# A transformer tower on one core: two additions and a normalisation in another place of VectorE's order

## The chip, the core and the metric

One NeuronCore of a Trainium2 chip runs the whole program as one launch. Five engines have a queue each and work in the order written, held only by semaphores: TensorE (PE) multiplies and transposes into PSUM, VectorE (DVE), ScalarE (ACT) and GpSimd (POOL) work element by element on 128 partitions, SyncE (SP) issues DMAs. The metric is the device time of one execution in microseconds.

## What is computed

Sixteen inputs of 128 x 512 are cut into 1024 patches of 64 values. Each batch goes through one tower of embedding, attention per head without a softmax, and a mixture of 16 experts, of which two count:

```python
h = embed(x) + pos_embed                               # (16, 1024, 64)
a = layernorm(h)
k, v = head_norm(a, kln), head_norm(a, vln)            # 8 heads of 8
h = h + (a @ (k^T v / N) + a)                          # per head
x = layernorm(h)
w, e = softmax(top_k(x @ gate_w + gate_b, 2))
y = x + sum_j w_j * (relu(x @ w1[e_j] + b1) @ w2[e_j] + b2)
out = h + layernorm(y) * gamma + beta
```

All 16 experts are computed for every token; a gate of zero takes away those that don't count. Everything is fp32.

## The kernel before

A token's 64 values lie along the free axis: a batch is a tile of 128 partitions by 8 blocks of 64 (`T * C` = 512). The 16 experts of 128 hidden values are regrouped into 16 chunks, and the 1024 tokens into two tiles of 512, so the FFN of a batch is 32 pieces: `hidden` (L914, x @ w1 into one of five PSUM tiles `ps`), relu and gate, then `combine` (L925, @ w2 summed in `py`). Even pieces are gated by DVE straight from PSUM (L726), odd ones go through ACT's relu (L489) and POOL's product (L351). Piece g of `hidden` waits until piece g - 5 has been read out of its `ps`.

`pipeline` runs steps s = -3 to 17 on each engine, a step has four rounds, and a round has 8 pieces (a burst). Around the bursts of batch s each engine's `step` places, by hand, work of other batches: embedding and first statistics of batch s+3, attention and second normalisation of s+2, routing of s+1, the end of s-1 and s-2. The order of those calls inside `step` is the whole schedule.

What the change touches, round by round:

- Round 1. PE ends it with `embed_patches(s+3)` (L838) into the PSUM tile `pm`. POOL takes the routing's power (`exp_gap`, L326) and `times_gamma(s-2)` (L337).
- Round 2. DVE makes the attention matrix (L619, L627), runs its burst, makes the gates of batch s+1 (L695 to L715), then `add_position` (L550: h = `pm` + posb), the head sums and the centred heads `hc` (L554 to L571). PE, after its burst, turns `yt` of batch s-1 into the same `pm` (`tokens_again`, L941), for which the position must have been added; then it does the attention of s+2 (L872) and a block of `combine`. ACT scales the attention (L419), spreads the gates (L447) and squares `hc` (L388). POOL adds the attention to h (`add_attention`, L321), and then the residual of s-2 (L343).
- Round 3. DVE runs its burst, adds the FFN output (`add_ffn`, L762: `yc` = `pm` + xn), and takes the statistics of h2 (L633, L641), a reciprocal (L647) and the shift (L651). PE, after its burst, turns the spread gates into `pm` (L900), for which `yc` must have been read. ACT copies them (L454), takes a root (L435), squares the centred tokens (L393), normalises h2 into xn in eight instructions with a scale and a bias per token (`normalise_again`, L428), and does `square_last` (L465) and `root_last` (L472). POOL subtracts the mean (`center_tokens`, L315).
- Round 0 of the next step. ACT takes the first norm's roots (`roots`, L399, L402), then its relu burst, copies x (L442), does `scale_last` (L479) and copies `py` (L460). DVE runs its burst and does `invert_last` (L766) and the head norms (L591 to L607). PE turns xn (L881) and multiplies the heads (`gram`, L854).

The semaphores that the prediction speaks of:

```python
pe.wait_ge(h_ready, min(k + 5, B))      # tokens_again(k), k = s-1
wait(pe, yc_ready, k - 1)               # turn_gates(k, 0), k = s+1
wait(dve, yn_ready, k)                  # add_ffn(k)
```

## Time and profile before

| | |
|---|---|
| three runs | 789.57, 790.24, 791.96 us; median 790.24 |
| profiled execution | 790.08 us, span of its instructions 788.0, mean granted clock of PE 0.945 |
| PE busy | 651.1 us, 83% of the span |
| PE weight loads | 319.4 us, 41% |
| DVE, POOL, ACT busy | 452.4, 449.2, 397.6 us: 57%, 57%, 50% |
| DMA | 11.22 MB, 14 GB/s |

Busy shares are means over rounds with different limits. The waits are therefore read on the timeline of a single step, engine by engine: the number in brackets is how long the engine was idle before a row, and what released it. A row with xN holds N instructions, its start is the first one's. Ends of matmuls are modelled, so a matmul's start to the next one's start says more than its length. The granted clock is a share of 2.4 GHz.

### The profile page before, as it was taken

Reading aid. Unit: us, or ns where it says so; the run is one execution under the profiler, and the core shown is the slowest. Engines: PE = TensorE matmul, PEld = TensorE weight load, DVE = VectorE, ACT = ScalarE, POOL = GpSimd, SP = SyncE. Lnnn points to the kernel's source line nnn. Section 1 sums busy time; section 2 is a strip of 40 time slices with the busy share of each in tenths; the row PEclk is TensorE's granted clock in tenths of the full one; section 3 lists DMA queues with packets and bytes.
Section 4 is the critical chain, followed back from the end, with each engine's and each line's share of the span. In section 5 each row is a group of like instructions: output and inputs, shape, how many; then the busy total and the mean of one; then the engine's idle time right before and its main releaser. Section 6 shows DMA issues by size and latency. Waiting matters only on the chain.

```text
span 788.0 us, 10881 instructions
## 1 busy us (share of the span) xinstructions
PE 651.1 (83%) x3136; PEld 319.4 (41%) x3136; DVE 452.4 (57%) x1387; ACT 397.6 (50%) x1106; POOL 449.2 (57%) x364
## 2 busy tenths in 40 slices
PE   2469997978889787897978979788897878999994
PEld 2344353433444434343443434334444343444341
DVE  3686766556656557456565655566555574565431
ACT  1343634737356373644737437373553736575535
POOL 1217565555746466475555755557474564768664
PEclk9999999989989899998989989899898999999997
DMA  4000000000000000000000000000000000000000
GB/s 149 14 15 15 0 1 1 0 1 28 0 28 2 26 2 1 27 1 27 1 1 27 2 27 1 1 27 1 28 0 28 1 0 15 1 14 1 15 13 28
DMA packets 5868, 11.22 MB, mean 14 GB/s; under 512 B 1041, under 2 KB 1330, under 8 KB 5682
## 3 DMA queue, kind: packets, MB, share of 16 engines
q1 hardware_dynamic: 5426, 10.24, 3.9%
q8 instruction: 26, 0.43, 0.2%
q10 hardware_dynamic: 288, 0.25, 0.1%
q14 instruction: 32, 0.26, 0.1%
q0 software_dynamic: 96, 0.04, 0.0%
HBM read 6.33 MB, written 4.19 MB: 13 GB/s over the span
## 4 chain that ended last, share of the span: by engine, by line
PE 42%; issue 24%; POOL 18%; ACT 11%; DVE 5%; DMA 1%; POOLq 0%; ACTq 0%; DVEq 0%
PE ps L914 15%; PE py L925 14%; POOL hg L351 10%; ACT xn L428 5%; ACT sq L465 3%; PE pa L854 2%; POOL res L343 2%; PE pm L887 2%; POOL hcen L315 2%; POOL egap L326 2%; PE py L932 2%; PE pa L872 1%; POOL yg L337 1%; PE pm L881 1%; ACT rl L489 1%
## 5 line engine op out<-in xcount | busy, mean ns | idle before, releaser
L351 POOL TENSOR_TENSOR hg<-rl,gt 128x512 f32<-128x512 f32 x256 | 324.0, 1301 | 214.1 <-ACT rl L489 214.1
L726 DVE SCALAR_TENSOR_TENSOR hg<-ps,nb,gt 128x512 f32<-128x512 f32 x256 | 191.9, 751 | 207.0 <-PE ps L914 188.3
L489 ACT ACTIVATE rl<-ps,b1s 128x512 f32<-128x512 f32 x256 | 172.1, 685 | 207.0 <-PE ps L914 205.4
L914 PE MATMUL ps<-xs,w1f 64*128 64x512 f32 x1024 | 258.7, 614 | 21.6 <-ACT rl L489 21.1
L925 PE MATMUL py<-hg,w2s 128*64 128x512 f32 x1024 | 249.8, 627 | 0.0
L914 PEld LDWEIGHTS ps<-xs,w1f 64*128 64x128 f32 x1024 | 119.0, 186 | 138.8 <-issue 100.7
L925 PEld LDWEIGHTS py<-hg,w2s 128*64 128x64 f32 x1024 | 71.2, 144 | 132.6 <-issue 124.3
L321 POOL TENSOR_TENSOR h<-osc,h 128x512 f32<-128x512 f32 x16 | 20.4, 1273 | 93.8 <-ACT osc L419 93.8
L419 ACT ACTIVATE osc<-pa,rstd 128x64 f32<-128x64 f32 x128 | 28.0, 330 | 89.0 <-PE pa L872 89.0
L941 PE MATMUL pm<-fixed_sb,yt 128*128 128x128 f32 x64 | 15.2, 383 | 53.4 <-DVE h L550 52.7
L428 ACT ACTIVATE xn<-h,shift,rstd 128x64 f32<-128x64 f32 x128 | 43.9, 425 | 0.5 <-DVE shift L651 0.5
L941 PEld LDWEIGHTS pm<-fixed_sb,yt 128*128 128x128 f32 x64 | 10.0, 193 | 66.1 <-issue 64.5
L326 POOL TENSOR_TENSOR egap<-fixed_sb,gap 128x8 f32<-128x8 f32 x16 | 26.5, 1654 | 11.4 <-DVE gap L671 11.4
L479 ACT ACTIVATE yn<-yc,rstd 128x64 f32<-128x64 f32 x128 | 32.2, 339 | 0.5 <-DVE rstd L766 0.5
L465 ACT ACTIVATE sq<-yc 128x64 f32<-128x64 f32 x128 | 30.6, 241 | 1.9 <-DVE yc L762 1.9
L872 PE MATMUL pa<-am,ht 128*128 128x128 f32 x128 | 28.9, 402 | 2.3 <-DVE am L627 2.3
L615 DVE COPY maug<-pa 65x65 f32<-65x65 f32 x16 | 3.6, 223 | 45.9 <-PE pa L854 45.9
L872 PEld LDWEIGHTS pa<-am,ht 128*128 128x128 f32 x128 | 27.1, 312 | 3.4 <-DVE am L627 2.6
L900 PE MATMUL pm<-fixed_sb,spread 128*128 128x128 f32 x64 | 10.6, 289 | 20.7 <-DVE yc L762 18.0
L854 PE MATMUL pa<-naug 128*65 128x65 f32 x256 | 20.0, 236 | 8.0 <-DVE naug L607 8.0
L838 PE MATMUL pm<-wt,xin 128*128 128x128 f32 x128 | 20.6, 311 | 6.9 <-DMA wt<-in_tok_w 6.9
L337 POOL TENSOR_TENSOR yg<-yn,vectors_sb 128x512 f32<-128x512 f32 x16 | 20.4, 1276 | 8.2 <-ACT yn L479 8.2
(94 smaller groups left out, 674.5 us busy)
## 6 DMA issues: line engine op xcount, KB each, us to landing
xin<-in_patches SPq DMA_DIRECT2D x16, 256.0 KB, 2.7
out<-res SPq DMA_DIRECT2D x16, 256.0 KB, 2.0
w1f<-in_w SPq DMA_DIRECT2D x1, 1024.0 KB, 4.9
w2f<-in_w SPq DMA_DIRECT2D x1, 512.0 KB, 5.7
posb<-in_pos SPq DMA_DIRECT2D x1, 256.0 KB, 4.5
fixed_sb<-in_fixed ACTq DMA_DIRECT2D x1, 140.0 KB
vectors_sb<-in_vectors ACTq DMA_DIRECT2D x1, 104.0 KB, 3.8
wt<-in_tok_w POOLq DMA_DIRECT2D x2, 16.0 KB, 4.7
```

Of the source, the lines that this page charges most:

```text
L326: nc.gpsimd.tensor_tensor(egap[:, :], euler[:, :], gap[:, :], ALU.pow).then_inc(egap_ready, 1)
L337: nc.gpsimd.tensor_tensor(blocks(yg), blocks(yn), over_blocks(gam), ALU.mult).then_inc(yg_ready, 1)
L351: nc.gpsimd.tensor_tensor(hg[g % GRING][:, :], rl[n % RRING][:, :], gt[par][:, tile_of(q)], ALU.mult).then_inc(gated_pool, 1)
L428: last = nc.scalar.activation(xn[k % 3][:, block_of(t)], h2[:, block_of(t)], ACT.Identity, bias=shift2[:, t:t + 1], scale=rstd2[:, t:t + 1])
L465: last = nc.scalar.activation(sq3[:, block_of(t)], yc[:, block_of(t)], ACT.Square, accum_out=ss3[:, t:t + 1])
L479: last = nc.scalar.activation(yn[:, block_of(t)], yc[:, block_of(t)], ACT.Copy, scale=rstd3[:, t:t + 1])
L489: nc.scalar.activation(rl[n % RRING][:, :], ps[g % SRING][:, :], ACT.Relu, bias=b1s[:, c:c + 1]).then_inc(relu_done, 1)
L726: nc.vector.scalar_tensor_tensor(hg[g % GRING][:, :], ps[g % SRING][:, :], nb1[:, c:c + 1], gt[par][:, tile_of(q)], ALU.max, ALU.mult).the ...
L854: last = nc.tensor.matmul(pa[0:C + 1, 0:C + 1], naug[:, t, :], naug[:, t, :], start=(t == 0), stop=(t == T - 1))
L872: last = nc.tensor.matmul(pa[:, j * P:(j + 1) * P], ht[:, j * P:(j + 1) * P], am[:, :], start=True, stop=True)
L914: nc.tensor.matmul(ps[g % SRING][:, :], w1f[rows, c * P:(c + 1) * P], xs[par][rows, :], start=True, stop=True).then_inc(s_done, 1)
L925: last = nc.tensor.matmul(py[tile * C:(tile + 1) * C, :], w2s[:, c * C:(c + 1) * C], hg[(g + tile) % GRING][:, :], start=c == 0, stop=c == ...
```

## The change

Five things are written in another place, and one moves to another engine. On DVE `add_position` (round 2) and `add_ffn` (round 3) stand ahead of the round's gate burst, and `invert_last` in round 1. The second normalisation is DVE's: eight TENSOR_SCALAR that subtract the mean and multiply by the reciprocal deviation in place of one instruction for the shift, and ACT's eight are gone. ACT does `square_last`, `root_last` and `scale_last` in round 1, a step later than the squares stood, and `roots` behind the relu burst of round 0. POOL does `times_gamma` in round 2 and `add_residual` in round 3. Of the diff, only the declarations of the tile `shift2` and its semaphore are left out.

```diff
@@ -363,14 +362,14 @@
                         add_beta(s + 1)
                     if r == 1 and has(s + 1):
                         exp_gap(s + 1)
-                    if r == 1 and has(s - 2):
-                        times_gamma(s - 2)
                     if r == 2 and has(s + 2):
                         add_attention(s + 2, par)
                     if r == 2 and has(s - 2):
-                        add_residual(s - 2)
+                        times_gamma(s - 2)
                     if r == 3 and has(s + 3):
                         center_tokens(s + 3, 1 - par)
+                    if r == 3 and has(s - 2):
+                        add_residual(s - 2)
 
             pipeline(pool, step)
 
@@ -420,15 +419,6 @@
                                                 scale=rstd1[par][:, t:t + 1])
                 last.then_inc(osc_ready, 1)
 
-            def normalise_again(k):
-                act.wait_ge(shift2_ready, k + 1)
-                wait(act, yc_ready, k - 2)
-                wait(act, x_turned, k - 2)
-                for t in range(T):
-                    last = nc.scalar.activation(xn[k % 3][:, block_of(t)], h2[:, block_of(t)], ACT.Identity,
-                                                bias=shift2[:, t:t + 1], scale=rstd2[:, t:t + 1])
-                last.then_inc(xn_ready, 1)
-
             def root_again(k):
                 act.wait_ge(stats_ready, k + 1)
                 wait(act, rstd2_ready, k)
@@ -495,19 +485,21 @@
 
             def step(s, par):
                 for r in range(ROUNDS):
+                    if has(s):
+                        relu_burst(s, r)
                     if r == 0 and has(s + 2):
                         roots(s + 2)
-                    if has(s):
-                        relu_burst(s, r)
                     if r == 0 and has(s + 1):
                         copy_x(s + 1, 1 - par)
-                    if r == 0 and has(s - 2):
-                        scale_last(s - 2)
                     if r == 0 and has(s - 1):
                         copy_y(s - 1)
                     if r == 1 and has(s + 2):
                         copy_t(s + 2)
                         copy_ht(s + 2)
+                    if r == 1 and has(s - 2):
+                        square_last(s - 2)
+                        root_last(s - 2)
+                        scale_last(s - 2)
                     if r == 2 and has(s + 2):
                         scale_attention(s + 2, par)
                     if r == 2 and has(s + 1):
@@ -521,11 +513,6 @@
                         root_again(s + 2)
                     if r == 3 and has(s + 3):
                         square_tokens(s + 3)
-                    if r == 3 and has(s + 2):
-                        normalise_again(s + 2)
-                    if r == 3 and has(s - 1):
-                        square_last(s - 1)
-                        root_last(s - 1)
 
             pipeline(act, step)
 
@@ -635,7 +622,7 @@
 
             def aggregate(k):
                 dve.wait_ge(halves_ready, 2 * k + 2)
-                wait(dve, shift2_ready, k)
+                wait(dve, xn_ready, k)
                 wait(dve, std2_ready, k)
                 for t in range(T):
                     last = nc.vector.bn_aggr(stats2[:, t, :], halves[:, t, :])
@@ -646,10 +633,14 @@
                 wait(dve, xn_ready, k)
                 nc.vector.reciprocal(rstd2[:, :], std2[:, :]).then_inc(rstd2_ready, 1)
 
-            def shift_again(k):
+            def normalise_again(k):
                 dve.wait_ge(rstd2_ready, k + 1)
-                nc.vector.scalar_tensor_tensor(shift2[:, :], stats2[:, :, 0], -1.0, rstd2[:, :], ALU.mult,
-                                               ALU.mult).then_inc(shift2_ready, 1)
+                wait(dve, yc_ready, k - 2)
+                wait(dve, x_turned, k - 2)
+                for t in range(T):
+                    last = nc.vector.tensor_scalar(xn[k % 3][:, block_of(t)], h2[:, block_of(t)],
+                                                   stats2[:, t, 0:1], rstd2[:, t:t + 1], ALU.subtract, ALU.mult)
+                last.then_inc(xn_ready, 1)
 
             def experts(buf):
                 return buf[:, :].rearrange("p (t e) -> p t e", e=NE)
@@ -778,10 +769,12 @@
                     if r == 2 and has(s + 2):
                         attention_matrix(s + 2)
                         add_identity(s + 2)
+                    if r == 2 and has(s + 3):
+                        add_position(s + 3, 1 - par)
+                    if r == 3 and has(s - 1):
+                        add_ffn(s - 1)
                     if has(s):
                         gate_burst(s, par, r)
-                    if r == 0 and has(s - 2):
-                        invert_last(s - 2)
                     if r == 0 and has(s + 2):
                         token_scale(s + 2, par)
                         head_denominators(s + 2)
@@ -795,6 +788,8 @@
                         top_places(s + 1)
                         places_as_floats(s + 1)
                         mark_experts(s + 1)
+                    if r == 1 and has(s - 2):
+                        invert_last(s - 2)
                     if r == 1 and s == -1:
                         out_bias()
                     if r == 2 and has(s + 1):
@@ -804,15 +799,12 @@
                         weigh_marks(s + 1)
                         sum_gates(s + 1)
                     if r == 2 and has(s + 3):
-                        add_position(s + 3, 1 - par)
                         head_sums(s + 3, 1 - par)
                         token_sums(s + 3)
                         token_mean(s + 3)
                         center_heads(s + 3, 1 - par)
                     if r == 2 and s == -2:
                         centre_out_weights()
-                    if r == 3 and has(s - 1):
-                        add_ffn(s - 1)
                     if r == 3 and has(s + 2):
                         statistics(s + 2, 0)
                         statistics(s + 2, 1)
@@ -821,7 +813,7 @@
                         head_squares(s + 3)
                     if r == 3 and has(s + 2):
                         scale_again(s + 2)
-                        shift_again(s + 2)
+                        normalise_again(s + 2)
                     if r == 3 and has(s + 3):
                         token_squares(s + 3)
 
```

DVE in round 2, from the second attention matrix on; before:

```order
L627 TENSOR_TENSOR am<-am,fixed_sb 128x128
L726 SCALAR_TENSOR_TENSOR hg<-ps,nb,gt 128x512 x4
L695 TENSOR_SCALAR gden<-egap 128x8
L699 RECIPROCAL wt<-gden 128x8
L703 TENSOR_TENSOR wt<-egap,wt 128x8
L708 TENSOR_TENSOR gat<-hit,wt 128x128
L709 TENSOR_TENSOR gat<-hit,wt 128x128
L715 TENSOR_TENSOR gates<-gat 128x128
L550 TENSOR_TENSOR h<-pm,posb 128x512
L554 TENSOR_REDUCE hsum<-h 128x64
```

and now:

```order
L614 TENSOR_TENSOR am<-am,fixed_sb 128x128
L537 TENSOR_TENSOR h<-pm,posb 128x512
L717 SCALAR_TENSOR_TENSOR hg<-ps,nb,gt 128x512 x4
L686 TENSOR_SCALAR gden<-egap 128x8
L690 RECIPROCAL wt<-gden 128x8
L694 TENSOR_TENSOR wt<-egap,wt 128x8
L699 TENSOR_TENSOR gat<-hit,wt 128x128
L700 TENSOR_TENSOR gat<-hit,wt 128x128
L706 TENSOR_TENSOR gates<-gat 128x128
L541 TENSOR_REDUCE hsum<-h 128x64
```

The row `h<-pm,posb` has come from behind the gates of the next batch to ahead of the burst `hg<-ps,nb,gt`; the head sums that read it (L541 in the changed file's lines) stay behind the gates.

DVE from `hc`, the last work of round 2, to round 0's burst; before:

```order
L571 TENSOR_TENSOR hc<-h,hmean 128x512
L726 SCALAR_TENSOR_TENSOR hg<-ps,nb,gt 128x512 x4
L762 TENSOR_TENSOR yc<-pm,xn 128x512
L633 BN_STATS halves<-h 128x6 x8
L641 BN_AGGR stats<-halves 128x2 x8
L578 TENSOR_REDUCE hss<-sq 128x64
L647 RECIPROCAL rstd<-std 128x8
L651 SCALAR_TENSOR_TENSOR shift<-stats,rstd 128x8
L583 TENSOR_REDUCE ss<-sqt 128x8
L726 SCALAR_TENSOR_TENSOR hg<-ps,nb,gt 128x512 x4
```

and now:

```order
L558 TENSOR_TENSOR hc<-h,hmean 128x512
L753 TENSOR_TENSOR yc<-pm,xn 128x512
L717 SCALAR_TENSOR_TENSOR hg<-ps,nb,gt 128x512 x4
L620 BN_STATS halves<-h 128x6 x8
L628 BN_AGGR stats<-halves 128x2 x8
L565 TENSOR_REDUCE hss<-sq 128x64
L634 RECIPROCAL rstd<-std 128x8
L641 TENSOR_SCALAR xn<-h,stats,rstd 128x64 x8
L570 TENSOR_REDUCE ss<-sqt 128x8
L717 SCALAR_TENSOR_TENSOR hg<-ps,nb,gt 128x512 x4
```

`yc<-pm,xn` stands ahead of the first burst, and `shift` has become the eight `xn`, ahead of the token sums and of the second burst.

ACT from the copies of the spread gates at the end of round 3; before:

```order
L454 ACTIVATE gt<-pm 128x512
L454 ACTIVATE gt<-pa 128x512
L435 ACTIVATE std<-stats,epsc 128x8
L393 ACTIVATE sqt<-hcen 128x512
L428 ACTIVATE xn<-h,shift,rstd 128x64 x8
L465 ACTIVATE sq,ss<-yc 128x64 x8
L472 ACTIVATE std<-ss,epsc 128x8
L399 ACTIVATE std<-ss,epsc 128x8
L402 ACTIVATE hstd<-hss 128x64
L489 ACTIVATE rl<-ps,b1s 128x512 x4
L442 ACTIVATE xs<-pm 128x512
L479 ACTIVATE yn<-yc,rstd 128x64 x8
```

and now, from the same place:

```order
L444 ACTIVATE gt<-pm 128x512
L444 ACTIVATE gt<-pa 128x512
L425 ACTIVATE std<-stats,epsc 128x8
L392 ACTIVATE sqt<-hcen 128x512
L479 ACTIVATE rl<-ps,b1s 128x512 x4
L398 ACTIVATE std<-ss,epsc 128x8
L401 ACTIVATE hstd<-hss 128x64
L432 ACTIVATE xs<-pm 128x512
L450 ACTIVATE yt<-py 128x512
L479 ACTIVATE rl<-ps,b1s 128x512 x4
L411 ACTIVATE tm<-pa 65x64
L407 ACTIVATE ht<-pm 128x512
```

`xn` is gone, `sq,ss` and the root after it are no longer ahead of the burst (they follow the row `ht`, with `yn` behind them), and the two roots `std` and `hstd` come after the burst.

## Rows read from the trace of the kernel before

**Rows 1.** Busy time by stage (step, rounds 1, 2): PE, PEld, DVE, ACT, POOL; clock.
```profile
283.16:330.95 47.79, 40.57 (x198) 19.75 (x196) 27.74 (x86) 24.67 (x70) 27.87 (x22) 0.93 0.04 11
295.02:305.36 10.34, 10.34 (x54) 5.11 (x53) 7.08 (x36) 3.46 (x6) 7.82 (x6) 1.00 0.01 2
305.36:321.15 15.79, 11.40 (x46) 5.79 (x45) 8.24 (x16) 5.96 (x14) 7.45 (x6) 0.78 0.00 0
```

**Rows 2.** The waits: who waited for whom, us in total, times, longest.
```profile
PE pm L941 <- DVE h L550: 52.7, 12, 4.4
PE ps L914 <- ACT rl L489: 21.1, 15, 1.6
```

**Rows 3.** Timeline, PE, rounds 2, 3 and 0: start, us, engine, line, op.
```profile
305.36 3.95 PE L914 MATMUL ps<-xs,w1f 64*128 64x512 f32 x16
...
313.70 1.09 PE L941 MATMUL pm<-fixed_sb,yt 128*128 128x128 f32 x4 [4.39 <-DVE h L550]
...
321.15 3.95 PE L914 MATMUL ps<-xs,w1f 64*128 64x512 f32 x16
326.38 0.63 PE L900 MATMUL pm<-fixed_sb,spread 128*128 128x128 f32 x4 [1.28 <-DVE yc L762]
...
330.95 3.09 PE L914 MATMUL ps<-xs,w1f 64*128 64x512 f32 x12
...
336.65 0.66 PE L881 MATMUL pm<-fixed_sb,xn 128*128 128x128 f32 x4
```

**Rows 4.** Timeline, DVE, rounds 2 and 3 of the same step.
```profile
312.87 0.68 DVE L550 TENSOR_TENSOR h<-pm,posb 128x512 f32<-128x512 f32 x1
...
314.67 0.69 DVE L571 TENSOR_TENSOR hc<-h,hmean 128x512 f32<-128x512 f32 x1
322.31 3.33 DVE L726 SCALAR_TENSOR_TENSOR hg<-ps,nb,gt 128x512 f32<-128x512 f32 x4 [6.95 <-PE ps L914]
...
328.64 0.46 DVE L651 SCALAR_TENSOR_TENSOR shift<-stats,rstd 128x8 f32<-128x8 f32 x1
```

**Rows 5.** Timeline, ACT and POOL, round 3 and the next round 0.
```profile
334.88 2.61 ACT L489 ACTIVATE rl<-ps,b1s 128x512 f32<-128x512 f32 x4
...
323.12 4.96 POOL L351 TENSOR_TENSOR hg<-rl,gt 128x512 f32<-128x512 f32 x4 [2.26 <-ACT rl L489]
328.03 1.05 POOL L315 TENSOR_TENSOR hcen<-h,nmean 128x512 f32<-128x512 f32 x1
```

**Rows 6.** Timeline, PE, DVE and POOL, round 2 of step 13.
```profile
686.70 3.95 PE L914 MATMUL ps<-xs,w1f 64*128 64x512 f32 x16
690.58 0.66 PE L941 MATMUL pm<-fixed_sb,yt 128*128 128x128 f32 x4
...
695.64 3.95 PE L914 MATMUL ps<-xs,w1f 64*128 64x512 f32 x16
...
694.02 1.39 DVE L715 TENSOR_TENSOR gates<-gat 128x128 f32<-128x128 f32 x1
...
693.99 1.27 POOL L321 TENSOR_TENSOR h<-osc,h 128x512 f32<-128x512 f32 x1 [0.35 <-ACT osc L419]
695.22 1.32 POOL L343 TENSOR_TENSOR res<-yg,hb 128x512 f32<-128x512 f32 x1
```

**Rows 7.** Timeline, DVE and POOL, ahead of the first step.
```profile
15.90 0.27 DVE L541 TENSOR_SCALAR kvaug<-fixed_sb,kwv 64x128 f32<-64x128 f32 x1
16.10 0.24 DVE L544 TENSOR_SCALAR kvaug<-fixed_sb,kwv 64x64 f32<-64x64 f32 x1
...
25.83 1.16 DVE L740 TENSOR_SCALAR nb<-b1s 128x16 f32<-128x16 f32 x1
...
25.69 1.27 POOL L321 TENSOR_TENSOR h<-osc,h 128x512 f32<-128x512 f32 x1 [13.22 <-ACT osc L419]
```

**Rows 8.** Timeline, DVE and ACT, end of the program.
```profile
777.50 0.69 DVE L762 TENSOR_TENSOR yc<-pm,xn 128x512 f32<-128x512 f32 x1 [4.65 <-PE pm L941]
...
780.85 2.02 ACT L479 ACTIVATE yn<-yc,rstd 128x64 f32<-128x64 f32 x8 [0.27 <-DVE rstd L766]
```

More of the change, by code:

```diff
@@ L149, in tower @@
         rstd2 = sb("rstd2", [P, T])
-        shift2 = sb("shift2", [P, T])
         xn = [sb(f"xn{i}", [P, T * C]) for i in range(3)]
@@ L210, in tower @@
             sem(x) for x in ("attended", "osc_ready", "h2_ready", "halves_ready", "stats_ready"))
-        std2_ready, rstd2_ready, shift2_ready, xn_ready, hb_ready = (
-            sem(x) for x in ("std2_ready", "rstd2_ready", "shift2_ready", "xn_ready", "hb_ready"))
+        std2_ready, rstd2_ready, xn_ready, hb_ready = (
+            sem(x) for x in ("std2_ready", "rstd2_ready", "xn_ready", "hb_ready"))
         x_turned, xs_ready = sem("x_turned"), sem("xs_ready")
```

## The prediction

> **What bounds the kernel now.** I read the views in this order: the waits, TensorE's (PE's) timeline of one step, the busy time by stage, and then the timelines of the engines that PE waits for. A step is one batch of the FFN's 32 chunks in four rounds; steps 2 to 12 repeat, so one of them, from 283.16 to 330.95, stands for all: 47.79 us [rows 1]. No engine is full in it: PE is the one whose order of work sets its length, and it stands still at three places.
>
> Round 2 [rows 1 to 3]: after its eight first-layer chunks (from 305.36) PE has to turn y back into `pm` (L941), and waits 4.39 us until VectorE (DVE) has added the position to the patch embedding of batch s+3 that still lies in `pm` (L550, at 312.87 [rows 4]). This wait stands there 12 times, 52.7 us in all. The embedding was PE's last work before 305.36, but DVE's queue has the gate burst and the routing weights of batch s+1 first. What PE does next is slow too: the granted clock over the round is 0.78, the time between the two levels of 1.2 and 2.4 GHz after the idle stretch, where round 1 has 1.00. The round takes 321.15 - 305.36 = 15.79 us.
>
> Round 3 [rows 3]: PE waits 1.28 us for the FFN sum `yc` (L762), which DVE makes after its gate burst; from 321.15 to 326.38 is 5.23 us where an undisturbed burst takes 690.58 - 686.70 = 3.88 [rows 6]: 1.35 lost.
>
> Round 0 [rows 2, 3, 5]: the burst takes 336.65 - 330.95 = 5.70 us, 1.82 too much. ScalarE (ACT) comes to its relu only at 334.88, behind the second normalisation, eight squares with sums and three roots, and the ring of five PSUM tiles is full.
>
> **What the change takes away.** In round 2 `add_position` moves ahead of the gate burst. The trace holds a round 2 with the same PE work and no such wait, in step 13, where batch s+3 doesn't exist: 695.64 - 686.70 = 8.94 us [rows 6], at full clock. Worth 15.79 - 8.94 = 6.85. The added wait of DVE for `embedded` stands just before the gate burst. The embedding is PE's last work of round 1, the first `ps` comes 322.31 - 321.15 = 1.16 us after a burst's start [rows 3, 4], and an addition of 0.68 that starts within 0.1 us fits with 0.4 to spare; without that cover it would cost up to 0.7. Behind it is queued the gating, for which PE's ring waits.
>
> In round 3 `add_ffn` moves ahead of the gate burst: the 1.35 goes. In round 0 ACT loses the normalisation, the squares and a root ahead of the burst, and the other two roots go behind it: the 1.82 goes. The three together are **10.02 us of 47.79**.
>
> The squares, the root and `scale_last` now stand in ACT's round 1, where ACT is busy 3.46 of 10.34 us [rows 1]. At the end of the program the squares, the root and DVE's reciprocal take 780.85 - 777.50 - 0.69 = 2.66 and the scaling 2.02 [rows 8]: 4.7, so 8.2 of 10.34, and relu is wanted only 1.2 into round 2. I cost them at nothing; without that room relu of round 2 would start late, by up to the 2.02 of the scaling. GpSimd (POOL) does gamma in round 2 and the residual in round 3. That moves the store on SP, and the patch load queued behind it, by some 10 us; the load still has most of two rounds before the embedding that reads it, so nothing. Swapping ACT's roots behind relu puts std later by a burst, but the Gram product that needs it comes after 5 us more of PE work.
>
> **What it gives back.** DVE gets eight TENSOR_SCALAR for the one small instruction it loses, and POOL shares something with DVE: at 25.83 a TENSOR_SCALAR of 128x16 took 1.16 us, until POOL's addition (25.69, 1.27 us) was over, while one of 64x128 took 0.27 with POOL idle [rows 7]. In step 13 `gates` at 694.02 took 1.39 us, because POOL's addition had begun 0.03 us before [rows 6]. So a DVE instruction of these kinds waits for the POOL instruction that is running.
> The Trainium skill speaks against this change here: SBUF — State Buffer, "SBUF: two separate sides", has a port pair that is locked for a whole instruction between GpSimd and a DVE instruction with two SBUF inputs or in a two-port mode, and VectorE: DVE Perf Modes, "Mode 2×_2P", counts fp32 tensor_scalar from SBUF to SBUF among the latter. The 1.16 of 25.83 agrees. By the rule the second term below can't be 0, and the best case would be 680 and not 666; by the rows it can, since the form with two scalars per partition met no running POOL in this trace.
>
> Round 3. In step 13 `gates` ended at 695.41, 8.71 us after the round's start [rows 6]; the head sums to `hc` are 314.67 + 0.69 - 312.87 - 0.72 = 1.77 more [rows 4]. In this stretch POOL now runs gamma (as 695.22, to 9.84 on this scale), which holds hmean some 0.2 us; then `add_ffn`, about 0.6 net. That is 11.2 to 11.3, where the gate burst could start at 8.94 + 1.16 = 10.10. The sixth chunk needs the first one's PSUM tile, so PE loses what DVE is late: **about 1.1**. Bounds: 0 (POOL's additions fall beside) and 2.4 (one more POOL instruction).
>
> Round 0. Take G as the start of round 3's gate burst on DVE. The row that answers to the normalisation, shift2 at 328.64, comes 6.33 after 322.31 [rows 4], 5.7 without the `yc` addition between. POOL's burst ends 328.08 - 322.31 = 5.8 after G [rows 4, 5], and `center_tokens` (1.05) and now `add_residual` (1.27) follow it. The first TENSOR_SCALAR gets in at about G + 6.8, POOL takes the next turn to 8.05, and the other seven run. Their pace: L541 to L544 is 0.20 us for 128 elements [rows 7], for 64 elements 0.13 to 0.17, so 1.05 for seven: G + 9.1, and token_squares (0.69, less overlap) to 9.75. PE's next round 0 begins 330.95 - 1.35 - 322.31 = 7.29 after G, and wants DVE 1.16 later, at 8.45: **1.3 late**. Bounds: 0, if no TENSOR_SCALAR waits (as L541), and 4.0, if POOL gets a turn after nearly every one: PE, held at its sixth chunk, leaves POOL two chunks to gate in round 0, half of 4.96, from 7.29 + 323.12 - 321.15 = 9.26 after G, and 9.26 + 2.5 + 0.7 - 8.45 is 4.0.
>
> **The sum.** 10.02 - 1.1 - 1.3 = 7.6 us a step, 12 steps (1 to 12): 91.2. At the edges, estimated with the same rows: the first normalisation, alone on its chain, about 2 us sooner; step 0 about 1; step 13 0.5 + 1.35; step 14 about 1.6, together 6.5 gained. The end loses: batch 14's squares and scaling now stand behind the last copy of y on ACT, and `add_ffn` of batch 15 must not overwrite `yc` before. From the addition at 777.50 to the end of the scaling at 782.87 is 5.37 [rows 8]; without the addition, 4.6 after the copy, which ends 0.7 before 777.50: 3.9 lost. So 788.0 - 91.2 - 6.5 + 3.9 = 694.2 us of span; the profiled execution had 790.08 for a span of 788.0, 0.16 under the median of 790.24: **696 us**.
>
> **The rivals.**
> *POOL hardly disturbs.* Both returned terms near 0: 10.0 a step, 120, and step 13 full: about 666. For it: 0.03 us decided in step 13, and some DVE instructions beside a running POOL show no delay. Against: the 1.16 at 25.83. With one of the two terms gone, 680.
> *Ping-pong.* The normalisation meets POOL again in round 0's chunks, and hc meets one more instruction in round 3: 1.27 each, 2.5 a step more, 30: 726; at both bounds (2.7 + 1.3 a step, 48) 744. For it: POOL's next chunk at G + 9.26 comes hardly after the last TENSOR_SCALAR at 9.1. Against: that one has its turn if it merely waits before POOL does.
> *The wait stays under another name.* L941 also needs y copied, and the attention after it `am` and `ht`. Round 2 would keep most of its 6.85: about 775. Against: ACT copies y in round 0, and step 13, which has the same conditions, shows none of these waits [rows 6].
> *Slower than before.* The mechanism is the shared access alone: 18 DVE instructions a step (eight TENSOR_SCALAR, ten that have two inputs or are small TENSOR_SCALAR) can each wait a POOL instruction of 1.27 on PE's path. It decides from 10.0 / 1.27 = 8 that do so beyond today's; with ten it is 12 x (12.7 - 10.0) = 32 more, about 822. Against: POOL has 22 instructions a step [rows 1], most of them beside PSUM-fed gating on DVE, and the bounds above stop at five.
>
> **How the numbers follow.** Forecast (683 to 706): 0.50. POOL hardly disturbs (662 to 683): 0.22. Ping-pong (706 to 750): 0.22. Wait under another name (750 to 785): 0.03. Slower: 0.02; no difference: 0.01. A measurement of this kernel can tell about 0.3%, 2.4 us, from no change. The range, 668 to 724, reaches into both neighbours; it leaves out a few hundredths of the first, about 0.1 of the second, and the last three. Faster 0.97, same 0.01, slower 0.02.
>
> **What would show it.** Round 2 of a repeated step at 8.9 us with granted clock 1.00 and no wait of L941 for h; no wait of L900 for `yc`; relu of round 0 about 1.2 us after the burst begins. TENSOR_SCALAR of `xn`: the first and the second far over 0.3 us, the rest near it; DVE's first gate 1.1 late in round 3 and 1.3 in round 0, and PE waiting there for DVE's gate. The prediction is wrong if the eight run at an even pace beside POOL (666 to 680), or if a third or fourth of them waits (726).

## The result, and the profile after

The changed kernel takes **697.69 us** (median of four runs, 696.86 to 698.45) against 789.93 of the kernel before on the same chip: ratio 0.883, 95% interval 0.881 to 0.885. The forecast was 696, range 668 to 724. The profiled execution took 698.41 us, its span 696.2.

Busy time by stage for a repeated step and its rounds 0, 1, 2, 3 (window and its length, then PE, PEld, DVE, ACT, POOL with the number of their instructions, then the granted clock, the DMA share and GB/s) answers to [rows 1]:

```profile
293.20:333.21 40.01, 39.53 (x198) 18.22 (x196) 31.77 (x94) 22.52 (x62) 28.04 (x23) 1.00 0.04 15
293.20:304.42 11.22, 10.90 (x62) 5.12 (x60) 7.15 (x15) 4.30 (x9) 7.45 (x6) 1.00 0.15 48
304.42:314.76 10.34, 10.34 (x54) 5.10 (x53) 7.28 (x37) 7.71 (x31) 6.57 (x5) 1.00 0.00 1
314.76:323.70 8.94, 8.94 (x45) 4.35 (x45) 7.94 (x12) 4.71 (x13) 6.61 (x6) 1.00 0.01 3
323.70:333.21 9.51, 9.35 (x42) 3.65 (x40) 9.41 (x31) 5.80 (x10) 7.41 (x7) 1.00 0.00 1
```

The step is 7.78 us shorter (47.79 to 40.01): round 2 by 6.85 (15.79 to 8.94, clock 0.78 to 1.00), round 3 by 0.29 (9.80 to 9.51), round 0 by 0.64 (11.86 to 11.22). DVE is busy for 9.41 of round 3's 9.51 us. The waits of [rows 2] are gone; what PE waits for now is DVE's gating (us in total, times, longest; first row PE itself, second its weight loads):

```profile
PE ps L906 <- DVE hg L717: 6.0, 23, 0.6
PEld ps L906 <- DVE hg L717: 36.1, 52, 1.4
```

PE's timeline, rounds 2, 3 and 0, beside [rows 3]:

```profile
314.76 3.95 PE L906 MATMUL ps<-xs,w1f 64*128 64x512 f32 x16
318.64 0.66 PE L933 MATMUL pm<-fixed_sb,yt 128*128 128x128 f32 x4
...
323.70 2.84 PE L906 MATMUL ps<-xs,w1f 64*128 64x512 f32 x10
326.70 1.98 PE L906 MATMUL ps<-xs,w1f 64*128 64x512 f32 x6 [0.16 <-DVE hg L717]
328.61 0.66 PE L892 MATMUL pm<-fixed_sb,spread 128*128 128x128 f32 x4
...
333.21 2.84 PE L906 MATMUL ps<-xs,w1f 64*128 64x512 f32 x10
336.38 1.98 PE L906 MATMUL ps<-xs,w1f 64*128 64x512 f32 x6 [0.33 <-DVE hg L717]
338.30 0.66 PE L873 MATMUL pm<-fixed_sb,xn 128*128 128x128 f32 x4
```

Round 2's burst and the turn of y behind it run through. The bursts of rounds 3 and 0 take 4.91 and 5.09 us where 3.88 is undisturbed: 1.03 and 1.21 lost. The bracket shows only a part of that (0.16, 0.33), as the matmuls ahead are stretched too; the distance between the rows tells it.

DVE in the same stretch (its two L717 rows are the gate bursts of rounds 2 and 3), then the first three of the eight normalising instructions by themselves:

```profile
314.87 0.69 DVE L537 TENSOR_TENSOR h<-pm,posb 128x512 f32<-128x512 f32 x1 [0.33 <-PE pm L830]
315.92 3.33 DVE L717 SCALAR_TENSOR_TENSOR hg<-ps,nb,gt 128x512 f32<-128x512 f32 x4 [0.36 <-PE ps L906]
...
320.59 1.25 DVE L699 TENSOR_TENSOR gat<-hit,wt 128x128 f32<-128x128 f32 x1
...
322.07 1.39 DVE L706 TENSOR_TENSOR gates<-gat 128x128 f32<-128x128 f32 x1
...
324.24 0.42 DVE L547 TENSOR_SCALAR hmean<-hsum 128x64 f32<-128x64 f32 x1
...
325.90 2.75 DVE L717 SCALAR_TENSOR_TENSOR hg<-ps,nb,gt 128x512 f32<-128x512 f32 x4
...
331.06 4.02 DVE L641 TENSOR_SCALAR xn<-h,stats,rstd 128x64 f32<-128x64 f32 x8
```

```profile
331.06 0.68 DVE L641 TENSOR_SCALAR xn<-h,stats,rstd 128x64 f32<-128x64 f32 x1
...
331.66 1.08 DVE L641 TENSOR_SCALAR xn<-h,stats,rstd 128x64 f32<-128x64 f32 x1
...
332.66 1.31 DVE L641 TENSOR_SCALAR xn<-h,stats,rstd 128x64 f32<-128x64 f32 x1
```

And POOL:

```profile
316.73 4.96 POOL L350 TENSOR_TENSOR hg<-rl,gt 128x512 f32<-128x512 f32 x4 [3.76 <-ACT rl L479]
322.06 1.27 POOL L320 TENSOR_TENSOR h<-osc,h 128x512 f32<-128x512 f32 x1 [0.36 <-ACT osc L418]
323.28 1.33 POOL L336 TENSOR_TENSOR yg<-yn,vectors_sb 128x512 f32<-128x512 f32 x1
326.70 4.98 POOL L350 TENSOR_TENSOR hg<-rl,gt 128x512 f32<-128x512 f32 x4 [2.10 <-ACT rl L479]
331.63 1.06 POOL L314 TENSOR_TENSOR hcen<-h,nmean 128x512 f32<-128x512 f32 x1
332.63 1.28 POOL L342 TENSOR_TENSOR res<-yg,hb 128x512 f32<-128x512 f32 x1
```

Read the two together by their ends. `gates` starts 0.01 us behind POOL's L320 and ends 0.13 behind it. Three normalising instructions end 0.06, 0.05 and 0.06 behind a POOL instruction each: the last gate (331.68), `center_tokens` (332.69), `add_residual` (333.91). The other five take 0.30 each, one every 0.22. The eight take 4.02 us; ahead of the first step, with POOL idle, 1.87:

```profile
31.33 1.87 DVE L641 TENSOR_SCALAR xn<-h,stats,rstd 128x64 f32<-128x64 f32 x8
```

A wait of the same kind stands ahead of `gates`: `gat` (L699) takes 1.25 us, where its twin L700 takes 0.28, and ends 0.15 behind POOL's last gate of round 2 (321.69). The kernel before has this one too (1.24 us at 311.19), so it is no cost of the change, but it is part of what makes DVE late in round 3.

At the end of the program, ACT and DVE (beside [rows 8]); the first row is the copy of y in the kernel before:

```profile
776.16 0.60 ACT L460 ACTIVATE yt<-py 128x512 f32<-128x512 f32 x1 [1.25 <-PE py L925]
...
680.40 0.60 ACT L450 ACTIVATE yt<-py 128x512 f32<-128x512 f32 x1 [6.34 <-PE py L917]
...
683.52 2.03 ACT L469 ACTIVATE yn<-yc,rstd 128x64 f32<-128x64 f32 x8 [0.27 <-DVE rstd L757]
685.68 0.69 DVE L753 TENSOR_TENSOR yc<-pm,xn 128x512 f32<-128x512 f32 x1 [2.20 <-ACT yn L469]
```

The last `add_ffn` comes 5.28 us after the copy of y starts; in the kernel before that was 776.16 to 777.50, 1.34.

### The profile page after: what moved, and what is told of

Same layout as the page of the kernel before. It is cut to its first block, busy times and chain, and to the rows that moved or that the text cites. A ratio compares the mean times of both kernels' runs of the same rounds, so it can differ in the third digit from the quotient of the medians.

```text
span 696.2 us, 10865 instructions
## 1 busy us (share of the span) xinstructions
PE 642.0 (92%) x3136; PEld 304.0 (44%) x3136; DVE 508.6 (73%) x1499; ACT 362.3 (52%) x978; POOL 451.4 (65%) x364
## 2 busy tenths in 40 slices
DMA packets 5868, 11.22 MB, mean 16 GB/s; under 512 B 1041, under 2 KB 1330, under 8 KB 5682
## 4 chain that ended last, share of the span: by engine, by line
PE 61%; DVE 25%; issue 10%; POOL 2%; ACT 1%; DMA 1%; POOLq 0%; DVEq 0%; ACTq 0%
PE ps L906 26%; PE py L917 20%; DVE xn L641 5%; DVE hg L717 5%; PE pa L846 3%; PE pm L830 2%; PE pm L879 2%; DVE gates L706 2%; PE py L924 2%; DVE halves L620 2%; DVE wt L694 1%; PE pm L873 1%; PE pm L839 1%; DVE hsum L541 1%; DVE stats L628 1%
## 5 line engine op out<-in xcount | busy, mean ns | idle before, releaser
L350 POOL TENSOR_TENSOR hg<-rl,gt 128x512 f32<-128x512 f32 x256 | 319.7, 1281 | 186.6 <-ACT rl L479 186.5
L906 PE MATMUL ps<-xs,w1f 64*128 64x512 f32 x1024 | 277.6, 616 | 6.0 <-DVE hg L717 6.0
L917 PE MATMUL py<-hg,w2s 128*64 128x512 f32 x1024 | 236.3, 598 | 0.0
L717 DVE SCALAR_TENSOR_TENSOR hg<-ps,nb,gt 128x512 f32<-128x512 f32 x256 | 185.5, 748 | 47.0 <-PE ps L906 35.1
L641 DVE TENSOR_SCALAR xn<-h,stats,rstd 128x64 f32<-128x64 f32 x128 | 57.0, 517 | 0.6
L320 POOL TENSOR_TENSOR h<-osc,h 128x512 f32<-128x512 f32 x16 | 20.4, 1272 | 25.9 <-ACT osc L418 25.9
L450 ACT ACTIVATE yt<-py 128x512 f32<-128x512 f32 x16 | 9.6, 598 | 46.9 <-PE py L917 46.9
L437 ACT ACTIVATE spread<-gates 128x1024 f32<-128x1024 f32 x16 | 17.0, 1061 | 26.0 <-DVE gates L706 26.0
L330 POOL TENSOR_TENSOR hb<-h,vectors_sb 128x512 f32<-128x512 f32 x16 | 26.1, 1633 | 0.0
L455 ACT ACTIVATION_READ_ACCUMULATOR sq<-yc 128x1 f32 x128 | 24.9, 195 | 0.0
L392 ACT ACTIVATE sqt<-hcen 128x512 f32<-128x512 f32 x16 | 10.1, 630 | 26.7 <-POOL hcen L314 26.7
```

What stands on the lines that cost most here:

```text
L350: nc.gpsimd.tensor_tensor(hg[g % GRING][:, :], rl[n % RRING][:, :], gt[par][:, tile_of(q)], ALU.mult).then_inc(gated_pool, 1)
L455: last = nc.scalar.activation(sq3[:, block_of(t)], yc[:, block_of(t)], ACT.Square, accum_out=ss3[:, t:t + 1])
L641: last = nc.vector.tensor_scalar(xn[k % 3][:, block_of(t)], h2[:, block_of(t)], stats2[:, t, 0:1], rstd2[:, t:t + 1], ALU.subtract, ALU.mult)
L717: nc.vector.scalar_tensor_tensor(hg[g % GRING][:, :], ps[g % SRING][:, :], nb1[:, c:c + 1], gt[par][:, tile_of(q)], ALU.max, ALU.mult).the ...
L906: nc.tensor.matmul(ps[g % SRING][:, :], w1f[rows, c * P:(c + 1) * P], xs[par][rows, :], start=True, stop=True).then_inc(s_done, 1)
L917: last = nc.tensor.matmul(py[tile * C:(tile + 1) * C, :], w2s[:, c * C:(c + 1) * C], hg[(g + tile) % GRING][:, :], start=c == 0, stop=c == ...
```

## The experiments

Of each edit the lines that move work are shown; "..." stands for lines in between, and the buffers, waits and semaphores that go with a longer edit are not shown.

### One part alone, or one part undone

**e1**, the kernel before with `add_position` alone moved:

```
                     add_identity(s + 2)
+                if r == 2 and has(s + 3):
+                    add_position(s + 3, 1 - par)
                 if has(s):
                     gate_burst(s, par, r)
```

> The kernel before with one edit: add_position ahead of round 2's gate burst. Theory (the position addition alone opens round 2): round 2 falls from 15.79 to 8.94 us, L941 no longer waits for h; round 3 keeps its wait for yc and gets about 0.5 more, because the head sums now run into it (10.3), round 0 stays at 11.86. A repeated step of 41.4 us, time about 714 us (708 to 722). Rival (the wait only changes its name, all parts are needed together): round 2 stays above 14 us and the time above 770.

Measured: 730.66 us, ratio 0.926 (0.923 to 0.929). Faster, but 17 us short of the theory. Round 2 did become 8.94. ACT's relu and PE's burst of a round 0 (the last row is from another step), then the busy time by stage of these two rounds 0 (columns as above):

```profile
308.84 1.82 ACT L489 ACTIVATE rl<-ps,b1s 128x512 f32<-128x512 f32 x3
...
304.29 3.09 PE L915 MATMUL ps<-xs,w1f 64*128 64x512 f32 x12
309.56 1.46 PE L915 MATMUL ps<-xs,w1f 64*128 64x512 f32 x4 [2.18 <-ACT rl L489]
...
396.70 1.13 PE L915 MATMUL ps<-xs,w1f 64*128 64x512 f32 x4 [2.18 <-ACT rl L489]
```

```profile
391.43:403.91 12.48, 10.30 (x62) 5.00 (x60) 5.47 (x10) 10.01 (x40) 6.64 (x5) 1.00 0.00 1
304.29:318.36 14.07, 11.89 (x62) 5.47 (x61) 5.13 (x10) 10.13 (x40) 6.64 (x5) 0.88 0.01 2
```

Relu came 4.55 us after the burst's start, where in the kernel before it was 3.93 [rows 5]. Round 0 is 12.48 or 14.07 instead of 11.86. Steps of 41.96 and some 43.6 us mostly take turns: both kinds have the same 2.18 us wait, in the longer one the granted clock then is 0.88. What I had left out: with round 2 short, POOL's `add_attention` comes just when DVE sums the gates. `gates` in the kernel before, then in e1, with POOL's addition:

```profile
312.66 0.29 DVE L715 TENSOR_TENSOR gates<-gat 128x128 f32<-128x128 f32 x1
...
292.46 1.39 DVE L715 TENSOR_TENSOR gates<-gat 128x128 f32<-128x128 f32 x1
...
292.44 1.26 POOL L321 TENSOR_TENSOR h<-osc,h 128x512 f32<-128x512 f32 x1 [0.36 <-ACT osc L419]
```

So `spread` (ACT, behind the late `gates`) and the head squares run into round 3, relu and POOL's gating there are 1 us late, and `center_tokens`, which ACT needs before it comes to round 0, with them.

**e12** tests that account: e1, but `add_attention` on POOL waits for the routing weights too, and `add_residual` follows gamma in round 1.

```
                 pool.wait_ge(osc_ready, k + 1)
+                wait(pool, gates_ready, min(k, B))
...
                     times_gamma(s - 2)
+                    add_residual(s - 2)
                 if r == 2 and has(s + 2):
                     add_attention(s + 2, par)
-                if r == 2 and has(s - 2):
-                    add_residual(s - 2)
```

> e1 (position alone moved, 730.7) with GpSimd kept off the routing weights: add_attention waits for the weights of batch s+1, and the residual follows gamma in round 1. In e1 round 0 was 14.07 instead of 11.86. Its trace has gates held by add_attention, so that spread and the head squares run to 296.4 on ScalarE and relu of round 3 starts 1.1 late, GpSimd's gating 1.0 late, center_tokens ends at 303.05, and ScalarE comes to relu of round 0 4.55 us after the burst's start instead of 3.93. Theory (that chain): relu of round 3 and all behind it come 0.7 to 0.9 sooner, the burst of round 0 is 5.7 to 6.0 instead of 6.66, the step 42.0 to 42.8 instead of 43.59: 714 us (708 to 722). Rival (ScalarE's own queue is too long with the shorter round 2, GpSimd has no part in it): 728 to 733.

Measured: 712.22 us, 0.901 (0.896 to 0.905). Round 0's burst took 5.90 us. In nine of the eleven steps 2 to 12 the step is 41.15, shorter than written, with round 0 at clock 1.00; steps 2 and 5 take 42.7 and 42.8, and the granted clock in their rounds 0 is 0.87 and 0.88. So POOL's place was the cause of most of that loss: 0.8 us of it in every step, and more where the clock no longer fell. The two edits on POOL were not tried apart. Why the clock fell in five of these eleven steps of e1, and in two here, stays open.

**e2**, the changed kernel with `add_position` back behind the routing weights:

```
-                if r == 2 and has(s + 3):
-                    add_position(s + 3, 1 - par)
...
                 if r == 2 and has(s + 3):
+                    add_position(s + 3, 1 - par)
                     head_sums(s + 3, 1 - par)
```

> The changed kernel with add_position back behind the gates of round 2. Theory: round 2 is 15.8 us again with the 4.4 us wait and the lower clock, but round 3 loses its 1.0 of lateness, since DVE has time for hc in the wait: a step of 40.0 + 6.85 - 1.0 = 45.9, time about 768 (762 to 775). Rival (the terms simply add, the lateness of round 3 has nothing to do with the shorter round 2): 698 + 12 x 6.85 = 780.

Measured: 767.33 us, 0.972 (0.970 to 0.975), as expected. The wait of PE for h is back, 12 times, 52.8 us, and round 3's burst is 3.88 again: its lateness came with the shorter round 2, and the terms don't simply add. All other parts together are worth 22 us without this one; this one alone was worth 59; together they give 92.

**e3**, the changed kernel with `add_ffn` back behind round 3's gating, and PE's turn of y held until the `yc` of the batch before is written (only the last batch needs that):

```
-                if r == 3 and has(s - 1):
-                    add_ffn(s - 1)
                 if has(s):
                     gate_burst(s, par, r)
...
+                if r == 3 and has(s - 1):
+                    add_ffn(s - 1)
                 if r == 3 and has(s + 2):
                     statistics(s + 2, 0)
```

> The changed kernel with add_ffn back behind round 3's gate burst (with a wait of PE for yc that only the last batch needs). Theory (DVE is now full in rounds 2 and 3, so what the addition does not delay before the burst it delays behind it): the wait for yc returns (1.3), the gate burst of round 3 is 0.6 less late, that of round 0 about 0.6 less late too: about 698 (691 to 705). Rival (the 1.35 of the prediction's second term is a gain of its own): 714.

Measured: 702.71 us, 0.890 (0.888 to 0.893). The wait for `yc` of 1.25 us is back (at 330.85). But the burst ahead of it is less late, so that round 3 is 10.20 us instead of 9.51, and round 0 gets 0.5 back: a step is only 0.2 longer, and steps 13 and 14 lose 2 us together. This part is worth 5 us, not the 16 of its wait.

**e4**, the changed kernel with the second normalisation back on ACT, behind the centred squares, and the small shift on DVE instead:

```
-                    normalise_again(s + 2)
+                    shift_again(s + 2)
...
                     square_tokens(s + 3)
+                if r == 3 and has(s + 2):
+                    normalise_again(s + 2)
```

> The changed kernel with the second normalisation back on ACT, as eight instructions behind square_tokens, and the one small shift on DVE; the squares and roots stay where the change puts them. Theory (the port shared with POOL costs the eight TENSOR_SCALAR 2.1 of their 4.0 us and makes round 0's gate burst 1.2 late): DVE is on time in round 0, ACT's relu comes about 1.7 late, of which the ring hides 0.9: 0.7 to 0.8 lost in place of 1.2, time about 692 (687 to 697). Rival (moving the normalisation off ACT is a gain of its own, as part of the 1.82): 1.8 lost in round 0, 705.

Measured: 688.73 us, 0.873 (0.871 to 0.875), step 39.40. So one part of the change, the normalisation on DVE, costs about 9 us here.

**e5**, the changed kernel with last squares, root, scaling and reciprocal back in rounds 3 and 0:

```
-                if r == 1 and has(s - 2):
-                    square_last(s - 2)
-                    root_last(s - 2)
-                    scale_last(s - 2)
...
                     square_tokens(s + 3)
+                if r == 3 and has(s - 1):
+                    square_last(s - 1)
+                    root_last(s - 1)
```

> The changed kernel with the last squares and their root back at the end of ScalarE's round 3 (batch s-1), the last scaling and VectorE's reciprocal back in round 0; the two front roots stay behind relu. In the changed kernel relu of round 0 starts at 334.42, 1.2 us after the burst, and VectorE's first gate at 335.59, 1.22 late; ScalarE's square of the centred tokens ends at 333.35. Eight squares (1.93) and a root (0.3) put behind it end at about 335.4, so relu would be about 1.0 late. Theory: PE already loses 1.2 there to VectorE, and both latenesses lie beside each other, so the step stays near 40.0 (40.0 to 40.4), while the tail gets its 3.9 us back: 695 us (691 to 700). Rival: the two add, or relu is as late as in the kernel before (1.82): a step of 41.0 or more, 706 to 716.

Measured: 692.11 us, 0.875 (0.872 to 0.878). The step is 40.01 as in the changed kernel, relu of round 0 is 1.07 late and nothing of it is seen; the last `add_ffn` comes 1.34 us after the copy again. This part of the change, too, costs (3.9 us, at the end) and gives nothing back in the steps. Of the 5.6 us between the two kernels another 1.8 lie ahead of step 0, which starts at 51.03 here and at 52.81 in the changed kernel; e8 and e9, with the same code up to there, differ as much (51.07 and 52.89), so they are not this edit's.

### Where POOL stands in the way

**e6**, the changed kernel with `add_residual` a step later, behind `add_beta` (with a fifth `hb` buffer, and the store a step later):

```
                     add_beta(s + 1)
+                if r == 0 and has(s - 3):
+                    add_residual(s - 3)
...
-                if r == 3 and has(s - 2):
-                    add_residual(s - 2)
```

> The changed kernel with GpSimd's add_residual moved out of round 3, into the next step's round 0 behind add_beta (five hb buffers, one more turn of the pipeline, the store one step later and behind the next patch load). The normalisation on VectorE is then followed round by center_tokens alone on GpSimd. Theory (a VectorE normalise instruction waits until the running GpSimd instruction ends): the third waiting normalise, 1.31 us, goes; of the 1.22 by which VectorE's gate is late in round 0, 1.0 to 1.28 goes, the step is 38.8 to 39.1 instead of 40.0, and the time 685 us (681 to 689). Rival (VectorE simply has eight instructions too many, and GpSimd is not what delays them): the step stays at 40.0, 696 to 700. Round 3 keeps its burst of 4.9 in both.

Measured: 686.2 us, 0.868 (0.864 to 0.872), step 39.00. In its trace (DVE, POOL, then PE's burst of round 0)

```profile
325.40 3.00 DVE L641 TENSOR_SCALAR xn<-h,stats,rstd 128x64 f32<-128x64 f32 x8
...
325.98 1.04 POOL L314 TENSOR_TENSOR hcen<-h,nmean 128x512 f32<-128x512 f32 x1
...
327.56 4.13 PE L906 MATMUL ps<-xs,w1f 64*128 64x512 f32 x16
```

the eight take 3.00 instead of 4.02, and of the 1.21 us 0.19 is left (PE's row is 4.13 long, an undisturbed one 3.95). No work was taken from DVE: POOL's instruction was what DVE waited for.

**e7**, the changed kernel where `add_attention` waits for the routing weights (the line shown at e12):

> The changed kernel, GpSimd's add_attention waits also for the routing weights of batch s+1, so that `gates` (1.39 us in the changed kernel, the first two weighings take 0.28 when nothing is in their way) can't meet it. Gamma stays behind it. Theory (VectorE and GpSimd take turns at the end of each other's instructions): the cost is only moved on. `gates` is 1.1 shorter, but hmean then meets add_attention and the next small instruction or hc meets gamma: hc ends between 0.3 before and 0.6 after where it did, round 3's burst stays at 4.5 to 5.5, time 694 to 706. Rival (it was `gates` alone): the 1.03 us of round 3 goes whole, burst 3.9, time 686 (683 to 690).

Measured: 698.88 us, 0.884 (0.881 to 0.887), no gain. DVE and POOL:

```profile
319.14 0.29 DVE L707 TENSOR_TENSOR gates<-gat 128x128 f32<-128x128 f32 x1
319.35 0.68 DVE L542 TENSOR_REDUCE hsum<-h 128x64 f32<-128x512 f32 x1
...
320.20 0.69 DVE L548 TENSOR_SCALAR hmean<-hsum 128x64 f32<-128x64 f32 x1
320.81 1.28 DVE L554 TENSOR_SCALAR nmean<-sum 128x8 f32<-128x8 f32 x1
...
319.57 1.27 POOL L321 TENSOR_TENSOR h<-osc,h 128x512 f32<-128x512 f32 x1 [0.81 <-ACT osc L419]
320.80 1.26 POOL L337 TENSOR_TENSOR yg<-yn,vectors_sb 128x512 f32<-128x512 f32 x1
```

`gates` takes 0.29 instead of 1.39. Then hmean meets POOL's addition, and nmean, eight elements a partition, meets gamma: 1.28 us instead of 0.16. The cost was handed on, and round 3's burst is 5.13. The sum over 512 elements (hsum) runs beside POOL at its usual length (0.68 us; 0.69 in the kernel before). The Trainium skill, SBUF — State Buffer, "Who interferes with whom", names tensor_reduce as one that never contends on this chip, and tensor_scalar and a tensor_tensor with two SBUF inputs as ones that can. These rows agree for the first two (hsum 0.68 us beside POOL; hmean 0.69 and nmean 1.28), and `gates` of the changed kernel (1.39 us) for the third.

**e8** takes gamma and the residual out of rounds 2 and 3, besides the wait of e7 (buffer and store as in e6):

```
+                if r == 0 and has(s - 3):
+                    times_gamma(s - 3)
...
+                if r == 1 and has(s - 3):
+                    add_residual(s - 3)
```

> The changed kernel with both: add_attention waits for the routing weights, and gamma and the residual go a step later on GpSimd, gamma to round 0 behind add_beta, the residual to round 1 behind exp_gap (the store with it). Beside VectorE's critical stretches only add_attention and center_tokens are left on GpSimd. Theory: round 3 loses 0.5 instead of 1.03 (hmean meets add_attention), round 0 loses 0 to 0.3 instead of 1.22: a step of 38.3 to 38.8, time 679 us (674 to 686). Rival (the cost moves on to the next free VectorE instruction, as naug or the marks in round 1): a step above 39.4, 690 or more.

Measured: 675.91 us, 0.856 (0.852 to 0.859), step 38.18. Bursts of rounds 3 and 0 take 4.07. Two meetings are left in its trace: hmean (0.69 us) meets `add_attention`, and the eight normalising instructions (2.62) POOL's last gate and `center_tokens`. PE is busy for the whole step at clock 1.00:

```profile
284.28:322.46 38.18, 38.18 (x198) 18.49 (x197) 30.14 (x94) 22.56 (x62) 27.89 (x22) 1.00 0.05 15
```

**e9** is e8 with batch 14's last squares, root, reciprocal (DVE) and scaling ahead of the last copy of y:

```
+                if r == 0 and s == B:
+                    square_last(s - 2)
+                    root_last(s - 2)
+                    scale_last(s - 2)
                 if r == 0 and has(s - 1):
                     copy_y(s - 1)
```

> The kernel of e8 (675.9), with one edit at the end of the program alone: the last squares, root, reciprocal and scaling of batch 14 stand ahead of the last copy of y instead of behind it. In the changed kernel the addition of batch 15 comes 5.28 us after that copy's start (680.40 to 685.68), in the kernel before 1.34 (776.16 to 777.50). Theory (the 3.9 us that the prediction wrote for the tail): 672 us (669 to 675), addition 1.3 to 1.4 after the copy. Rival (something else is late there then, as the store or the residual): 675 to 678.

Measured: **671.41 us**, 0.849 (0.845 to 0.853), the fastest here, faster than the kernels before and after; the last addition comes 1.34 us after the copy.

**e10** is e9 with e4's edit:

> e9 with the second normalisation back on ScalarE, as in e4. On the changed kernel that edit gained 9 us, since VectorE's eight instructions met GpSimd; here GpSimd's residual is out of their way. Theory: on VectorE they now end before PE wants the gate (0.2 lost in round 0), on ScalarE relu is still late by as much as in e4, where PE lost 0.59: a step 0.3 to 0.5 longer than e9's, 676 us (673 to 680), so VectorE is the better place once the way is clear. Rival (ScalarE is the better place anyhow): 664 to 671.

Measured: 675.1 us, 0.855 (0.850 to 0.859). The two intervals overlap, but the steps are steady in both traces, 38.57 against 38.18, and PE waits for relu in round 0:

```profile
327.09 1.13 PE L921 MATMUL ps<-xs,w1f 64*128 64x512 f32 x4 [0.32 <-ACT rl L490]
```

So with POOL out of the way the normalisation is no longer dearer on DVE.

**e11** is e8 with e5's edit:

> e8 with the edit of e5: last squares and root back in ScalarE's round 3, last scaling in round 0. On the changed kernel this cost the steps nothing, because VectorE was 1.2 late in round 0 and hid that ScalarE's relu was 1.0 late. In e8 VectorE is no longer late there. Theory (hidden, not free): PE now waits for relu in round 0, 0.6 to 1.1 a step more, less 3.9 to 5.6 at the end: 681 us (676 to 686). Rival (relu had room all along): 670 to 672, the end's gain alone.

Measured: 684.57 us, 0.867 (0.863 to 0.871): the number of the theory, and the theory is wrong all the same. Round 0's burst is 4.06, with no wait for relu. The 1.05 us a step are lost in round 1 (ACT, POOL, then PE):

```profile
298.01 2.02 ACT L470 ACTIVATE yn<-yc,rstd 128x64 f32<-128x64 f32 x8 [5.27 <-POOL yg L337]
...
296.65 1.27 POOL L337 TENSOR_TENSOR yg<-yn,vectors_sb 128x512 f32<-128x512 f32 x1
...
301.14 1.13 PE L908 MATMUL ps<-xs,w1f 64*128 64x512 f32 x4 [0.79 <-ACT rl L480]
```

The scaling in round 0 must not overwrite `yn` before gamma has read it, and in e8 gamma stands in that very round; ACT waits 5.27 us, and the copy of y and relu of round 1 behind it. What the squares alone would cost there, this run doesn't tell.

Relu's rows of five kernels, taken together, show how much room it had. Relu is wanted 1.2 us after a burst starts. Late by 2.73 (before), 2.92 (e12), 1.48 (e4 and e10) and 1.06 (e11), it cost PE 1.82, 2.02, 0.59 and at most 0.18: each time about 0.9 less. DVE's first gate, late by 1.04 and 1.22 in the changed kernel, cost 1.03 and 1.21.

## Why the prediction was right, point by point

**What bounds the kernel, and round 2.** Right, to the row: 8.94 us at full clock, add_position 0.11 us after the burst's start (314.87) and no DVE gate late (315.92, 1.16 after). e2 shows that nothing else in the change gives this gain. But the 6.85 can't be had alone: e1 gained 5.1 a step on average (steps 2 to 12), since other work that round 2's stall had hidden came out in rounds 3 and 0.

**The other two waits.** 1.35 and 1.82 did go, but they were no gains of their own: 0.29 and 0.64 are left of them, e3 puts `add_ffn` at 5 us in all, and e4 and e5 show that of round 0's three edits two cost more than they give; the third, the roots behind relu, was not undone by itself. My sum has this as a difference of terms, and as a difference it held.

**Round 3, about 1.1.** 1.03 measured, and the cause is the one named: `gates` 1.39, and hmean 0.42 (0.18 in the kernel before). e7 and e8 show that it is a chain of turns and not one meeting.

**Round 0, 1.3.** 1.21 measured, but two steps of the account failed, and their errors cancelled. "The first TENSOR_SCALAR gets in at about G + 6.8" was wrong: it got in at the boundary ahead of `center_tokens`, and so three waited, not two. "For 64 elements 0.13 to 0.17" was mis-sized: the pace with two scalars a partition is 0.22. With G at 325.90 the eight ended at 9.18 after it (335.08), where I had 9.1: the size was luck, the kind of cost was not. By my own list a third waiting instruction was to mean 726; it didn't, since the first one's wait lay earlier, before POOL's two additions. The rival *POOL hardly disturbs* falls by e6: the form with two scalars a partition waits too; *ping-pong* is real (nmean in e7), but the changed kernel pays it within the terms above.

**The sum.** 7.78 a step for 7.6; steps 1 to 12 gave 93.6 us (572.2 to 478.6) for 91.2. The start was off by more: 3 us were written as gained by the first normalisation and step 0, and step 1 begins 1.5 later than before (94.75 for 93.24). The first normalisation brought 1.26 us (turn of x at 33.26 instead of 34.52), not 2, and the start lost it again (from one batch's gate logits on PE to the next batch's, the first two distances are 25.59 and 42.84, before 25.16 and 41.22). Steps 13 and 14 gained 1.95 and 1.73, for 1.85 and 1.6 written. The end lost the 3.94 that was written (5.28 less 1.34), and e9 gave them back. Span 694.2 forecast, 696.2 measured: the 4.5 us missing at the start are half covered by what the steps gave beyond the forecast, so part of the closeness of the total is luck.

**ACT's round 1 and the store.** Costed at nothing, rightly: ACT is busy 7.71 of 10.34 us there, and no wait for relu or for the patches appears in round 2.

## What to carry to other kernels

When two engines share an access, count the boundaries: list what each has queued in the critical stretch, and give each waiting instruction the end of the other's running one. Taking away a single meeting hands the cost to the next small instruction (e7); taking the other engine's work out of the whole stretch ends nearly all of it (e8, 22 us; 0.19 is left in each of the two bursts). And undo each part of a change that gained: here one part carried it, two cost more than they gave, and one of these two stopped doing so once POOL's work had been moved (e10).

## What the runs showed of the hardware

An instruction of eight elements a partition can cost 1.28 us (nmean in e7), as much as POOL's whole addition, where it takes 0.16 alone. When DVE waits, it gets in at the end of POOL's running instruction even if POOL has the next one queued, and POOL gets in between two DVE instructions that stand back to back: 0.68, 1.08 and 1.31 us for instructions of 0.30. A TENSOR_SCALAR with two scalars from SBUF goes every 0.22 us for 64 elements a partition, when POOL is idle.

The granted clock of a round 0 with one and the same 2.18 us wait of PE was 1.00 (2.4 GHz) in some steps of e1 and 0.88, between that and the lower level of 1.2 GHz, in others, which made a difference of 1.6 us in the round.
